# Expert rows turned by a transposing transfer and joined by ScalarE, in place of TensorE transposes

## The diff under test

The expert rows in HBM change their layout: each row of 512 float32 words is kept as 1024 half words, first the 512 low halves and then the 512 high halves. GpSimd parts the halves of `xn` once, before the scatters. Each row tile is then turned by a transposing transfer of 128 x 1024 half words, issued by ScalarE two units ahead into one of two buffers (`x_turned`), and ScalarE joins the halves again with one strided copy into `xe_t`. TensorE no longer transposes rows. GpSimd reloads a row buffer when its turning transfer has landed.

```diff
--- before.py
+++ after.py
@@ -95,7 +95,8 @@
         key_parts = nc.dram_tensor("key_parts", [KPAD, H * P], bf16, kind="Internal").ap()
 
 
-        expert_in = nc.dram_tensor("expert_in", [(MAXT + 1) * P, D], f32, kind="Internal").ap()
+
+        expert_in = nc.dram_tensor("expert_in", [(MAXT + 1) * P, 2 * D], u16, kind="Internal").ap()
         expert_out = nc.dram_tensor("expert_out", [(MAXT + 1) * P, D], f32, kind="Internal").ap()
 
 
@@ -213,7 +214,9 @@
         def slot_for(n):
             return 0 if n == 0 else 1 + (n - 1) % RING
 
-        x_rows = xt[:, 0:2 * D].rearrange("p (b d) -> p b d", b=2)
+        x_rows = xt[:, 0:2 * D].bitcast(u16).rearrange("p (b c) -> p b c", b=2)
+
+        x_turned = [a.bitcast(u16).rearrange("p (r q) -> p r q", q=P) for a in (xt[:, 6 * D:7 * D], arena_b[:, 8 * D:9 * D])]
         xe_t = xt[:, 2 * D:4 * D].rearrange("p (b k q) -> p b k q", b=2, k=DC)
         y_rows = xt[:, 4 * D:6 * D].rearrange("p (b d) -> p b d", b=2)
 
@@ -225,6 +228,7 @@
         v_fs = [v_f, xt[:, 0:KPAD]]
 
         x_t = xt[:, :].rearrange("p (k q) -> p k q", k=DC)
+        xn_halves = xt[:, :].bitcast(u16).rearrange("p (t h d) -> p t h d", t=T, h=2)
         attn = xt[:, :].rearrange("p (t d) -> p t d", t=T)
 
         zero_tile = xt[:, KPAD:KPAD + D]
@@ -319,7 +323,8 @@
         s_win = [sem(f"weights_in_{i}") for i in range(RING + 1)]
         s_wready = sem("expert_weights_ready")
         s_xr = [sem("expert_rows_in_0"), sem("expert_rows_in_1")]
-        s_xtr = sem("expert_rows_transposes_done")
+        s_half = sem("normed_halves_parted")
+        s_turn = [sem("expert_rows_turned_0"), sem("expert_rows_turned_1")]
         s_xec = sem("expert_rows_transposed_copied")
         s_h = sem("up_products_done")
         s_silu = sem("silu_done")
@@ -448,7 +453,8 @@
                 if kt == 0:
                     sp.wait_ge(s_ztile, 1)
                 for rows, a in ZEROED[len(ZEROED) * kt // KT:len(ZEROED) * (kt + 1) // KT]:
-                    sp.dma_start(rows[a * P:(a + 1) * P, :], zero_tile).then_inc(s_xz, 16)
+                    sp.dma_start(rows[a * P:(a + 1) * P, :],
+                                 zero_tile.bitcast(u16) if rows is expert_in else zero_tile).then_inc(s_xz, 16)
                 if kt in GROUP_AT and kt < KT - 1:
                     transpose_values(GROUP_AT[kt])
             sp.wait_ge(s_kp[T % 2], 16 * ((KT + 1) // 2))
@@ -772,16 +778,6 @@
                               arena_a[0:IW[c], bass.ds(col + UPC + c * D, D)], start=(c == 0), stop=(c == IC - 1))
                 last.then_inc(s_y, 1)
 
-            def transpose_rows(s, q):
-
-                pe.wait_ge(s_xr[q], rows_in(s, q))
-                if not isinstance(s, int) or s >= 1:
-                    pe.wait_ge(s_xec, s)
-                for k in range(DC):
-                    last = nc.tensor.transpose(ps[:, 0, k * P:(k + 1) * P], x_rows[:, q, k * P:(k + 1) * P],
-                                               ident[:, :])
-                last.then_inc(s_xtr, 1)
-
             def shared(u, number, t, column_of, column_before):
 
                 q = u % 2
@@ -802,7 +798,6 @@
                 if u in (0, PRE - T):
                     pe.wait_ge(s_wready, part + 1)
                 shared(u, u, t, part * SLOT, shared_step(max(u - 1, 0))[0] * SLOT)
-            transpose_rows(0, 0)
 
             def column(s):
 
@@ -824,7 +819,6 @@
                 found = look_up()
                 transpose_hidden(u - 1, 1 - b)
                 up(src, col, b, 1).then_inc(s_h, 1)
-                transpose_rows(s + 1, 1 - q)
                 down(u - 1, col_before, 1 - b)
                 return found
 
@@ -990,22 +984,34 @@
                     last = nc.scalar.copy(h_t[0:IW[c], q, c * P:(c + 1) * P], ps[0:IW[c], 5, c * P:(c + 1) * P])
                 last.then_inc(s_ht, 1)
 
-            def copy_rows(s, q):
-
-                act.wait_ge(s_xtr, s + 1)
-                nc.scalar.copy(xe_t[:, q, :, :], ps[:, 0, :].rearrange("p (k q) -> p k q", k=DC)).then_inc(s_xec, 1)
+            def turn_rows(s, q):
+
+                act.dma_start_transpose(x_turned[q], x_rows[:, q, :]).then_inc(s_turn[q], 16)
+
+            def join_halves(s, q):
+
+                act.wait_ge(s_turn[q], rows_in(s, q))
+                nc.scalar.copy(xe_t[:, q, :, :].rearrange("p k q -> p (k q)").bitcast(u16)
+                               .rearrange("p (r h) -> p r h", h=2),
+                               x_turned[q].rearrange("p (h k) q -> p (k q) h", h=2)).then_inc(s_xec, 1)
 
             act.wait_ge(s_xz, 16 * len(ZEROED))
             for u in range(PRE):
                 if u:
                     copy_hidden(u - 1, (u - 1) % 2)
                 silu(u, u % 2)
-            copy_rows(0, 0)
+            for q in range(2):
+                act.wait_ge(s_xr[q], rows_in(q, q))
+                turn_rows(q, q)
+            join_halves(0, 0)
 
             def routed(s, q):
+                act.wait_ge(s_xec, s + 1)
+                act.wait_ge(s_xr[q], rows_in(s + 2, q))
                 copy_hidden(PRE + s - 1, (PRE + q + 1) % 2)
+                turn_rows(s + 2, q)
                 silu(PRE + s, (PRE + q) % 2)
-                copy_rows(s + 1, 1 - q)
+                join_halves(s + 1, 1 - q)
 
             act.wait_ge(s_slots, 1)
             pairs = act.value_load(n_pairs[0:1, 0:1], min_val=(MINT + 1) // 2, max_val=MAXT // 2)
@@ -1015,6 +1021,8 @@
             for u in range(PRE, SU):
                 copy_hidden(pairs * 2 + u - 1, (u - 1) % 2)
                 silu(pairs * 2 + u, u % 2)
+            for q in range(2):
+                act.wait_ge(s_turn[q], pairs * 16 + 16)
             copy_hidden(pairs * 2 + SU - 1, 1)
 
 
@@ -1505,13 +1513,20 @@
                                     ALU.mult).then_inc(s_wps, 1)
 
 
+            for t in range(T):
+                pool.wait_ge(s_xn, T + t + 1)
+                p.tensor_copy(xn_halves[:, t, :, :],
+                              xn[:, t, :].bitcast(u16).rearrange("p (d h) -> p h d", h=2)).then_inc(s_half, 1)
+            pool.wait_ge(s_half, T)
+
             pool.wait_ge(s_rows, 1)
             pool.wait_ge(s_xz, 16 * len(ZEROED))
             for n in range(T * TOPK):
                 t, j = divmod(n, TOPK)
                 rows = P if t < T - 1 else TAIL
                 p.indirect_dma_start(out=expert_in, out_offset=bass.IndirectOffsetOnAxis(ap=slot_i[0:rows, j, t:t + 1], axis=0),
-                                     in_=xn[0:rows, t, :], in_offset=None).then_inc(s_scat[j], 16)
+                                     in_=xn_halves[0:rows, t, :, :].rearrange("p h d -> p (h d)"),
+                                     in_offset=None).then_inc(s_scat[j], 16)
             for j in range(TOPK):
                 pool.wait_ge(s_scat[j], 16 * T)
 
@@ -1531,7 +1546,7 @@
 
 
                 for q in range(2):
-                    pool.wait_ge(s_xtr, b * 2 + q + 1)
+                    pool.wait_ge(s_turn[q], rows_in(b * 2 + q, q))
                     load_rows(b * 2 + q + 2, q)
                     if not first:
                         store_rows(b * 2 + q - 2, q)
```

## The computation

```python
# x: (8, 100, 512) after the attention block; xt: its layernorm, 800 x 512
scores = softmax(xt @ Wg.T)                       # 16 experts
topi = top_k(scores limited to the best 2 of 4 groups, 4)
h = silu(xt @ W1[e].T) * (xt @ W3[e].T)           # inner width 352
y = sum over the token's 4 experts of weight * (h @ W2[e].T)
z = silu(xt @ Ws1.T) * (xt @ Ws3.T) @ Ws2.T       # shared, inner width 704
out = x + tanh(g_ffn) * (y + z)
```

## The kernel as it stood

| what | value |
|---|---|
| time, median of 3 (lowest, highest) | 1048.98 us (1046.87, 1051.36) |
| profiled execution, its span | 1048.64 us, 1047.1 us |
| routed tiles (line 1345 copies, one each) | 34 |
| down product's first matmul, two successive tiles | 847.48 and 855.56 us |
| TensorE busy, 830 to 985 us | 155.00 us, granted clock 1.00 |
| DMA engines' busy share, 830 to 985 us | 0.49 |
| ScalarE busy, 830 to 985 us | 31.07 us |
| line 781 (row transposes), the first matmul to the last | 710.1 to 984.8 us, 140 of them |
| last scatter landed; first row load; first transposes; then | 704.26 + 2.23; 707.12 + 2.98; 1.14 us until the up product at 712.57 |
| ScalarE copy of turned rows, line 996 | 0.59 us |
| GpSimd waits for `slot_i` before the first scatter | 59.8 us |

### Its profile

How to read it: one execution, slowest core, us unless ns; L and a number is a source line. 1 busy time by engine, 2 the same in 40 slices (tenths; PEclk the granted TensorE clock), 3 DMA queues, 4 the chain that set the end, 5 groups by cost and what they waited for, 6 DMA issues and landing times.

```text
span 1047.1 us, 16611 instructions
## 1 busy us (share of the span) xinstructions
PE 983.5 (94%) x5718; PEld 498.6 (48%) x5719; DVE 627.8 (60%) x1120; ACT 509.9 (49%) x1058; POOL 450.4 (43%) x319
## 2 busy tenths in 40 slices
PE   6999999879999999999999899999999999999993
PEld 3444444324334444444444457555656665666551
DVE  5686675499989999999999665811111111111156
ACT  2432223259999999999999822111211222121110
POOL 2053333227977777777677820371111111111165
PEclk9999999979999999999999998999999999999997
DMA  9974654678888888888776644144544654643155
GB/s 334 207 260 192 210 190 189 179 159 142 136 134 133 141 143 130 138 143 148 131 139 103 104 171 171 71 180 146 194 182 162 233 192 184 239 171 129 50 168 156
DMA packets 268272, 172.45 MB, mean 165 GB/s; under 512 B 239344, under 2 KB 239344, under 8 KB 265904
## 3 DMA queue, kind: packets, MB, share of 16 engines
q1 hardware_dynamic: 258512, 140.14, 54.7%
q0 software_dynamic: 9696, 31.47, 8.8%
HBM read 68.67 MB, written 44.63 MB: 108 GB/s over the span
## 4 chain that ended last, share of the span: by engine, by line
PE 52%; POOL 15%; DVE 11%; ACT 9%; issue 7%; DMA 5%; POOLq 0%; SPq 0%; DVEq 0%; ACTq 0%
PE ps L751 17%; POOL arena_a L1495 10%; PE ps L771 9%; ACT arena_a L936 7%; PE ps L603 6%; PE ps L586 6%; PE ps L563 6%; DVE span_max L1166 5%; POOL expert_in L1513 2%; PE ps L645 2%; PE ps L688 2%; DMA q_t<-parts 2%; PE ps L781 1%; PE ps L762 1%; POOL arena_b L1552 1%
## 5 line engine op out<-in xcount | busy, mean ns | idle before, releaser
L1166 DVE TENSOR_REDUCE span_max<-ps 128x1 f32<-128x481 f32 (+2 forms) x400 | 351.3, 904 | 21.0 <-PE ps L603 12.8
L936 ACT ACTIVATE arena_a<-ps,exp_bias,q_step 128x962 uint8<-128x962 f32 (+1 forms) x288 | 330.2, 1157 | 23.7 <-DVE exp_bias L1186 12.5
L1495 POOL CAST arena_a<-arena_a 128x3072 bf16<-128x3072 uint8 x100 | 274.3, 2752 | 123.3 <-DMA arena_a<-arena_a 113.8
L603 PE MATMUL ps<-arena_a,q_t 128*128 128x481 bf16 (+1 forms) x864 | 226.2, 376 | 20.0 <-DVE span_max L1166 8.0
L751 PE MATMUL ps<-arena_a,xt 128*128 x544 | 172.2, 459 | 1.8 <-issue 1.8
L1327 DVE TENSOR_TENSOR proj_d<-ps,proj_f 128x352 f32<-128x352 f32 x48 | 25.1, 524 | 200.5 <-ACT proj_f L984 200.5
L990 ACT COPY proj_r<-ps 128x128 f32<-128x128 f32 x144 | 28.4, 270 | 224.2 <-PE ps L762 224.2
L603 PEld LDWEIGHTS ps<-arena_a,q_t 128*128 128x128 bf16 x864 | 62.8, 98 | 150.9 <-ACT arena_a L936 69.5
L771 PE MATMUL ps<-arena_a,proj_r 128*128 (+3 forms) x288 | 133.5, 600 | 0.7 <-ACT proj_r L990 0.7
L751 PEld LDWEIGHTS ps<-arena_a,xt 128*128 128x128 f32 x544 | 100.4, 190 | 61.2 <-issue 17.9
L645 PEld LDWEIGHTS ps<-v_q,arena_a 128*128 128x128 bf16 x2400 | 75.5, 96 | 28.1 <-POOL arena_a L1495 9.8
(11 more groups left out here) (167 smaller groups left out, 917.7 us busy)
## 6 DMA issues: line engine op xcount, KB each, us to landing
arena_a<-in_w_up SPq DMA_DIRECT2D x18, 1408.0 KB, 6.4
arena_a<-in_w_down SPq DMA_DIRECT2D x18, 768.0 KB, 8.4
key_parts<-parts SPq DMA_DIRECT2D x23, 512.0 KB, 2.7
expert_in<-xt SPq DMA_DIRECT2D x42, 256.0 KB, 3.0
xt<-expert_in POOLq DMA_DIRECT2D x36, 256.0 KB, 3.0
expert_out<-xt POOLq DMA_DIRECT2D x34, 256.0 KB, 2.3
arena_a<-in_ctx_t SPq DMA_DIRECT2D x3, 1536.0 KB, 13.2
expert_out<-xt SPq DMA_DIRECT2D x17, 256.0 KB, 3.1
```

The lines of the kernel that those rows point to most:

```text
L603: last = mm(ps[:, bank + b, 0:w], q_t[:, head, t * P:(t + 1) * P], k_t[head % NK][:, a:a + w], start=True, stop=True)
L936: nc.scalar.activation(halves[:, :, a:a + w], ps[:, bank:bank + 2, 0:w], ACT.Exp, bias=exp_bias[:, n % 2:n % 2 + 1], scale=step_of, accum_ ...
L1166: v.tensor_reduce(span_max[:, n % 2, j:j + 1], ps[:, bank:bank + len(blocks), 0:w], AX.XY, ALU.max).then_inc(s_max, 1)
L1495: p.tensor_copy(p_t[n % NPT].rearrange("p c q -> p (c q)").rearrange("p (j i) -> p j i", j=2), pt_u8[n % NT8].rearrange("p (i j) -> p j i" ...
```

## A guess before measuring

The prediction took TensorE, busy for all of 155 us, to set the routed stage's pace. Its terms summed as 1049 - 15 (transposes) + 4 (first tile) = 1038 us, between 1028 and 1058; faster 0.62.

## On the chip

The kernel now needs 1.1% less time.

The changed kernel takes 1037.16 us, the median of 4 runs (1035.81 to 1037.65), against 1049.67 us before in the same comparison (1046.87 to 1051.36). The ratio is 0.989, with a 95% interval from 0.987 to 0.9909. The profiled execution has a span of 1035.0 us.

What follows compares the result with a forecast made beforehand.

Steps and rivals of the forecast that it cites:

- 0.44 us of saving per tile: Routed stage, TensorE: removing four row transposes saves 0.44 us, start to down product's start; times 34 tiles, 15 us.
- ScalarE keeps up: Routed tile, ScalarE: transfer issue fits a 1.8 us gap; join of 1.2 us ends 0.7 us before the up product.
- strongest way to the slower side: ScalarE sets the pace if issue takes 3 us or join 2 us: tiles 8.3 us, near 1060 us; slower given 0.22.
- The transfers hide: Routed stage, DMA: a turning transfer lands in 4.0 us against about ten of slack; DMA only half used before.
- The parting copies: GpSimd, before the scatters: the copies fall into its 59.8 us wait for the slots.
- The first tile: Start of routed stage: waits once for transfer and join, 4.0 + 1.2 us instead of 1.1 + 0.6; about 4 us lost.
- The sum: Whole kernel: 15 us saved over 34 tiles, 4 us lost once at the first tile, giving 1038 us.

Runs made afterwards that it cites:

- second comparison: The changed kernel run again, unaltered, on the same chip as the half filled wait: 1038.68 us against 1048.34 us for the kernel before, ratio 0.991.

## Review

### Why the prediction was right

The forecast was 1038 us, and the kernel took 1037.16 us (1038.68 us in a second comparison).

**The main cause.** In the routed stage TensorE has no gap (155 of 155 us busy), and four transposes of each tile's rows stood in its order. Without them successive down products are 7.64 us apart in place of 8.08, and 33 such distances take 252.23 us in place of 266.70: 14.47 us. That it is the transposes and nothing else was shown from both sides. With four transposes of the identity put back at their place, and all else as changed, the 33 tiles took 266.70 us again and the kernel 1052.54 us. With the kernel before merely robbed of its transposes (its routed rows stay unturned; no turning transfers, no join) they took 252.23 us and the kernel 1031.77 us.

**0.44 us of saving per tile, not 0.60.** The trace lists the four transposes with 0.60 us, and the forecast took the distance between their start and the start of the product behind them. That was right: the durations overlap (transposes from 855.12 for 0.60 us, the product behind them already from 855.56), and they would have promised 34 x 0.60 = 20 us.

**ScalarE keeps up.** The forecast put the join at 1.2 us, its end 0.7 us ahead of the next up product, and the issue of the transfer inside a gap of 1.8 us. Measured were a join of 1.15 us, its end at 845.54 against a start at 846.41, and an issue of 1.25 to 1.52 us that delays no silu. With the join made twice ScalarE was busy 1.05 us longer in each tile, the tile grew by 0.48 to 8.12 us and the kernel to 1055.17 us; from that the slack is 1.05 - 0.48 = 0.57 us. The forecast's strongest way to the slower side, ScalarE as the pace near 1060 us, was therefore a real one and was missed by about half a microsecond a tile. Its price was set too high: the forecast gave 8.3 us a tile to a join of 2 us and more, and 2.20 us of joining gave 8.12.

**The transfers hide.** A turning transfer was taken at 4.0 us, from transfers of another shape, against ten of slack. The median is 4.4 us and the slowest 8.1 us; a transfer issued at 841.67 is joined at 852.03. The DMA engines' share rose from 0.49 to 0.73, row loads landed after 3.8 us in place of 3.0, and the tiles took not a hundredth of a microsecond longer than in the kernel without any turning. The parting copies, seven of 1.04 us, ended at 632 us, 36 us before GpSimd could begin to scatter.

**Half words.** The float32 rows are parted and joined so that the transposing transfer gets elements of two bytes. The Trainium skill, page "DMA: Bandwidth & Descriptors", section "DMA Transpose (X-bar)", lists only 2-byte types for it, on the path that the microcode takes. Here the trace shows 128 x 1024 uint16 on both sides of the join; no run tried four-byte elements.

**The first tile: near in size, by luck, and wrong in its make-up.** The forecast let the first tile wait for a transfer and a join, 4.0 + 1.2 us, where it had 1.1 + 0.6 us, and called that about 4 us (its numbers give 3.5). From the issue of the first row load to the first down product it took 15.85 us in place of 11.05, 4.8 us more; as the forecast counted this tile's 0.44 us of transposes with the other 33, 5.2 us stand against its 4. Only 7.80 - 5.45 = 2.35 us of them are the longer wait up to the first up product. In the trace the transfer took 3.34 us and the join 1.16, where the transposes took 0.70 and their copy 0.59; and the up product came 0.20 us behind the join, where it had come 1.14 us behind the copy.

The other 2.9 us are the step that the forecast left out: the idle wait before the first product, 5.70 us long, let TensorE's granted clock fall from 1.00 to 0.50, and the first up product took 5.06 us in place of 2.63. From the first up product to the first down product it was 8.05 us in place of 5.60, although 0.44 us of transposes had gone from between them. With that wait filled by eight matmuls that nobody needs, the clock stayed at 1.00, the first tile took 12.85 in place of 15.77 us, and the kernel 1035.82 against 1038.68 us. The Trainium skill's page "TensorE: Matmul & The Clock Gate", Part 1, knows these two levels, 1.2 GHz after idling and 2.4 GHz when busy; the trace agrees, 0.50 and 1.00.

**Why 1037.16 is near 1038.** The sum was -15 + 4 = -11 us; the parts measured are -14.5 for 33 tiles and +4.8 for the first, together -9.7 us. The second comparison shows that difference, 1038.68 - 1048.34 = -9.7 us. The first shows -12.5 us. Of the 2.8 us between, the two traces have 2.4 in stretches that the change doesn't order (1.4 us up to the first row load and 1.0 us at the end), and over eight executions these stretches vary by 2.8 and 1.6 us. That they are noise is read from this spread, not shown by a run of their own. So the saving per tile was forecast rightly, and that the whole came within 1 us is in part luck.

### What to carry to other kernels

Where one engine has no gap, price what leaves it by the distance between the starts around it, not by listed durations; here 0.44 us and not 0.60, and the sum over the tiles came true to half a microsecond. Work moved to an idle engine is free only up to the slack on the chain that it joins: reckon the end of the added work against the start of its reader (0.57 us here), since one more pass of 1.05 us turned a 1% gain into a 0.6% loss. A software pipeline that gets one step deeper pays at its first unit, and if that leaves TensorE idle for some microseconds, the products behind the wait can be dearer as well (here 5.06 us in place of 2.63): look at the granted clock there.

### What the runs showed of the hardware

- An idle stretch of 5.70 us was followed by products at half the granted clock in the changed kernel (up product 5.06 us); 1.77 us idle in the kernel before, 1.10 us in the kernel without any turning, and 0.84 us behind the filling, left it at full speed (2.63 us each). With the same 5.70 us in the kernel with the transposes put back, the up product took 4.20 us, since the clock rose again before its end (0.77 on average from 719 to 720 us of a product that ran from 716.25 to 720.45), so the size of the loss varied from 1.6 to 2.4 us for that product.
- A float32 matmul stands twice in the trace: eight matmuls of 352 columns are 16 entries in 4.90 us, 0.3 us an entry and 0.6 us a matmul. The float32 transposes stand once, and four of 128 columns took 0.44 us of TensorE's order, 0.11 us each.
- Issuing a transposing transfer of 128 x 1024 half words kept ScalarE's sequencer for 1.25 to 1.52 us in the changed kernel (2.05 us once, in the kernel whose first wait was filled with 16 matmuls), while the copies before it on the same engine were still running (841.82 to 842.25 inside 841.67 to 843.09).
- A rise of the DMA share from 0.53 to 0.75 left the pace of a stage bound by TensorE unchanged at 252.23 us for 33 tiles.
